# A two-layer graph network: rest edges dealt out 350 to a partition instead of 392 per run, with a pipelined row-making stage

## The edit

Rest edges are numbered through all runs, and each partition scans 350 consecutive ones, whichever run they come from. For this `draw_rest` writes each run's compacted list to memory, works out for each partition where its 350 begin in up to three runs, reads three stretches back by indirect DMA and merges them. Runs that go on across a partition's edge are mended by the carry, with a mask of its own. The stage that makes rows gets two output buffers in PSUM; VectorE only evacuates in it. Taking apart follows it for groups 0 and 1 and moves into slots 1, 3 and 5 for the others. The squares' parts move from slots 0 to 4 into slots 0, 2, 4, 6 and 7, each with its own signal.

```diff
-REST = 392
+REST = 350
+LANE = REST + 1
+LIST = 416
+LEAST = REST // 2
...
+SPLIT_SLOT = {1: 2, 3: 3, 5: 4}
+SQUARE_SLOT = {0: 0, 2: 1, 4: 2, 6: 3, 7: 4}
...
+        pre_turn = ps[:, 0:2].rearrange("p a b -> p (a b)")
+        pre_out = [ps[:, 2 + 3 * i:5 + 3 * i].rearrange("p a (h c) -> p (a h) c", h=2)[:, 0:GT] for i in range(2)]
...
+            sp.wait_ge(lists_ready, 1)
+            sp.dma_start(rest_lists[0:P * LIST].rearrange("(p k) a -> p (k a)", p=P), r_bits[:, 0:LIST])\
+                .then_inc(lists_out, 16)
+            sp.dma_start(rest_lists[P * LIST:].rearrange("(p k) a -> p (k a)", p=P), r_bits[:, 0:4])\
...
+            def dense_pre(d):
+                for g in range(NG):
+                    act.wait_ge(turned, ITEM_BASE[d] + g)
+                    act.wait_ge(product, ITEM_BASE[d] + max(g - 1, 0))
+                    nc.scalar.copy(lhs[:, g % 2, :], pre_turn[:, 0:GT * P]).then_inc(copied, 1)
...
+            pool.wait_ge(lists_out, 32)
+            for i in range(3):
+                nc.gpsimd.indirect_dma_start(
+                    out=drawn[i], out_offset=None, in_=rest_lists,
+                    in_offset=bass.IndirectOffsetOnAxis(ap=laneI[:, i:i + 1], axis=0)).then_inc(lanes_in, 16)
...
+                    if a % GT == 0 and s < PAIRS:
+                        pe.wait_ge(y_parts, NG * l + a // GT + 1)
...
-                    if b == 0 and q == 0:
-                        pe.wait_ge(parts_ready, k + 1)
+                    if b == 0:
+                        pe.wait_ge(squares_ready, NG * l + q + 1)
...
+            def dense_pre(l, d, source, gate):
+
+                def turn_group(g):
+                    pe.wait_ge(copied, ITEM_BASE[d] + g)
+                    pe.wait_ge(gate, g + 1)
+                    for t in range(GT):
+                        m = nc.tensor.transpose(pre_turn[:, t * P:(t + 1) * P],
+                                                source[:, (g * GT + t) * F:(g * GT + t + 1) * F], ident[:])
+                    m.then_inc(turned, 1)
+
+                pe.wait_ge(evac, EVAC_BASE[d])
+                if l == 1:
+                    pe.wait_ge(scales_ready, NG)
+                turn_group(0)
+                for g in range(NG):
+                    if g + 1 < NG:
+                        turn_group(g + 1)
+                    pe.wait_ge(copied, ITEM_BASE[d] + g + 1)
+                    pe.wait_ge(evac, EVAC_BASE[d] + max(g - 1, 0) * EVAC[d])
+                    for t in range(GT):
+                        m = nc.tensor.matmul(pre_out[g % 2][:, t, :], lhs[:, g % 2, t * P:(t + 1) * P],
+                                             weights[:, W_PRE[l]:W_PRE[l] + 2, :].rearrange("p a f -> p (a f)"),
+                                             start=True, stop=True)
+                    m.then_inc(product, 1)
...
+            def split_rows(g):
+                take_apart(tiles(Y[:], g), tiles(MEAN, g), g, 0)
+                dve.sem_inc(y_parts, 1)
...
+                link(v.tensor_scalar(lane_at, NODE[:, 0:1], float(REST), None, ALU.mult))
+                link(v.tensor_scalar(near, ends_up_to, lane_at, None, ALU.is_le))
+                link(v.tensor_reduce(passed, near, AX.X, ALU.add))
+                link(v.tensor_tensor(far, near, ends_up_to, ALU.mult))
+                link(v.tensor_reduce(end0, far, AX.X, ALU.max))
+                link(v.scalar_tensor_tensor(far, near, OUT_OF_RANGE, ends_up_to, ALU.mult, ALU.add))
+                link(v.tensor_reduce(end1, far, AX.X, ALU.min))
+                link(v.tensor_scalar(near, ends_up_to, end1, OUT_OF_RANGE, ALU.is_le, ALU.mult))
+                link(v.tensor_tensor(near, near, ends_up_to, ALU.add))
+                link(v.tensor_reduce(end2, near, AX.X, ALU.min))
+                link(v.scalar_tensor_tensor(base, passed, float(LIST), lane_at, ALU.mult, ALU.add))
+                for i, end in enumerate((end0, end1, end2)):
+                    link(v.scalar_tensor_tensor(lane_start[:, i:i + 1], base, float(i * LIST), end,
+                                                ALU.add, ALU.subtract))
+                link(v.tensor_scalar(lane_start, lane_start, 0.0, float(P * LIST + 4 * P - LANE), ALU.max, ALU.min))
+                link(v.tensor_copy(laneI, lane_start))
...
+                dve.wait_ge(lists_out, 32)
+                dve.wait_ge(lanes_in, 16 * 3)
+                j, late = r_k[:, 0:LANE], r_mask[:, 0:LANE]
+                left = base
+                for block, end in zip(drawn[1:], (end1, end2)):
+                    link(v.tensor_tensor(left, end, lane_at, ALU.subtract))
+                    link(v.tensor_scalar(late, j, left, None, ALU.is_ge))
+                    link(v.copy_predicated(drawn[0], late, block))
+                link(v.tensor_scalar(r_bits[:, 0:REST], drawn[0][:, 0:REST], 4095, None, ALU.bitwise_and))
+                link(v.tensor_scalar(rest_idx[:], r_bits[:, 0:REST], float(NT * P - 1), None, ALU.min))
...
-                    if s < NG:
-                        square_parts(s)
-                        if s == NG - 1:
-                            dve.sem_inc(parts_ready, 1)
+                    if s in SPLIT_SLOT:
+                        split_rows(SPLIT_SLOT[s])
+                    if s in SQUARE_SLOT:
+                        square_parts(SQUARE_SLOT[s])
+                        dve.sem_inc(squares_ready, 1)
...
-                    v.tensor_tensor(tiles(C[:], g), acc[:, :, 0:F], over_n(V_BPRE[l], GT), ALU.add)\
-                        .then_inc(evac, 1)
-                    v.tensor_copy(tiles(Y[:], g), acc[:, :, F:2 * F]).then_inc(evac, 1)
-                    dve.wait_ge(evac, g * EVAC[d] + (EVAC_BASE[d] + EVAC[d]))
-                    dve.sem_inc(rows_ready, 1)
-                    take_apart(tiles(Y[:], g), tiles(MEAN, g), g, 0)
+                    made = pre_out[g % 2]
+                    v.tensor_copy(tiles(Y[:], g), made[:, :, F:2 * F]).then_inc(rows_ready, 1)
+                    v.tensor_tensor(tiles(C[:], g), made[:, :, 0:F], over_n(V_BPRE[l], GT), ALU.add)\
+                        .then_inc(evac, EVAC[d])

                 evacuate(d, split)
-                dve.sem_inc(y_parts, 1)
+                dve.wait_ge(rows_ready, NG * (l + 1))
+                open_scan(main, looped=False)
+                split_rows(0)
+                split_rows(1)
```

More of the change, by code:

```diff
@@ L113 @@
 SCANNED = [range(s * REST // NSLOT, (s + 1) * REST // NSLOT) for s in range(NSLOT)]
+SPLIT_SLOT = {1: 2, 3: 3, 5: 4}
+SQUARE_SLOT = {0: 0, 2: 1, 4: 2, 6: 3, 7: 4}
+for _s, _g in SPLIT_SLOT.items():
+    assert _s + 2 <= _g * GT // 2
+for _s, _g in SQUARE_SLOT.items():
+    assert (0, _g) not in [u for _t in range(_s + 1) for u in UNITS[_t]]
 SUM, EXTREME = 0, 1
@@ L161, in gnn_kernel @@
         rest_rows = nc.dram_tensor("rest_rows", [P * STEPS, 1], I32).ap()
+        rest_lists = nc.dram_tensor("rest_lists", [P * LIST + 4 * P, 1], I32).ap()
         saved_idx = nc.dram_tensor("saved_idx", [P, STEPS + 2 * WIN], I32).ap()
@@ L207, in gnn_kernel @@
         runm = sb("runm", [P, 3, P])
+        lanem = sb("lanem", [P, 2, P])
         cin = sb("cin", [P, 2, P + 1])
@@ L248, in gnn_kernel @@
         o += P * PT // 2
+        upper = rowsf[:, o:o + P]
+        o += P
         assert o <= 2 * WIN * F
@@ L311, in gnn_kernel @@
         half_up, half_down, last_k, run_first = (tiny[:, i:i + 1] for i in (34, 35, 33, 32))
+        run_count, carried, lane_whole = (tiny[:, i:i + 1] for i in (42, 43, 44))
+        ends_up_to = lanem[:, 0, :]
+        lane_start = slices[:, 0:3]
+        laneI = slices.bitcast(I32)[:, 4:7]
         at = [cf[:, i * STEPS:(i + 1) * STEPS] for i in range(4)] + \
@@ L318, in gnn_kernel @@
         r_kI, r_int0, r_int1, r_bits, r_mask = (t.bitcast(I32) for t in at[7:12])
+        drawn = [t.bitcast(I32)[:, 0:LANE] for t in (r_load, r_open, r_head)]
         r_shift = histf[:, 0:P]
@@ L369, in gnn_kernel @@
         parts_ready = sem("parts_ready")
+        squares_ready = sem("squares_ready")
         summed = sem("summed")
@@ L377, in gnn_kernel @@
         rest_in = sem("rest_in")
+        upper_made = sem("upper_made")
+        lists_ready = sem("lists_ready")
+        lists_out = sem("lists_out")
+        lanes_in = sem("lanes_in")
         rest_ends = sem("rest_ends")
@@ L802, in main_scan @@
                 k = 2 + l
-                act.wait_ge(y_parts, l + 1)
+                act.wait_ge(y_parts, NG * l + 1)
                 load_block(0, 0)
@@ L868, in _ @@
             for l in range(2):
-                dense(f"pre{l}")
+                dense_pre(f"pre{l}")
                 main_scan(l)
@@ L926, in _ @@
             gather_chunks(1)
+            nc.gpsimd.memset(upper, 1.0).then_inc(upper_made, 1)
+            pool.wait_ge(upper_made, 1)
+            nc.gpsimd.affine_select(out=upper, in_=upper, compare_op=ALU.is_ge, fill=0.0,
+                                    base=0, pattern=[[1, P]], channel_multiplier=-1).then_inc(upper_made, 1)
```

(82 more changed lines are left out.)

5 lines of the change are left out of this document (removed).

## The program it belongs to

```python
xi = x @ W_pre[:Fin]; xj = x @ W_pre[Fin:]
h = xi[dst] + xj[src] + b_pre
mean = segment_sum(h, dst, N) / degc
std = sqrt(relu(segment_sum(h * h, dst, N) / degc - mean * mean) + EPS_VAR)
mx = segment_max(h, dst, N); mn = segment_min(h, dst, N)
agg = concatenate([mean, mx, mn, std])
out = concatenate([x, agg, agg * amp, agg * att]) @ W_post + b_post
return out @ W_lin + b_lin           # twice, each with a layer norm and a residual
```

## Baseline

| what | value |
|---|---|
| time, median of 3 runs | 2262.95 us (2244.24 to 2269.78) |
| profiled execution, own time beside its span | 2262.23 us, span 2260.4 us |
| busy: TensorE matmul, VectorE, GpSimd, ScalarE | 1513.3, 1562.9, 918.4, 423.6 us |
| mean granted TensorE clock | 0.852 |
| 700 to 740 us (first slots of layer 0): VectorE, TensorE busy | 36.71 and 25.75 us of 40 |
| 1000 to 1200 us (middle slots of layer 0): VectorE, TensorE busy | 141.89 and 155.61 us of 200 |
| 1455 to 1465 us, then 1465 to 1475 us (start of layer 1's slots): VectorE busy | 9.28 and 0.18 us of 10 |

### One profiled run, no edit

The page is one execution under the profiler, slowest core; times in us unless marked ns, Lnnn a source line. Parts: engine busy times, 40 slices in busy tenths (PEclk is TensorE's granted clock), DMA queues, the critical chain, the costliest instruction groups (busy, mean ns, idle before and its releaser), DMA issues.

```text
span 2260.4 us, 31367 instructions
## 1 busy us (share of the span) xinstructions
PE 1513.3 (67%) x11438; PEld 1090.5 (48%) x11438; DVE 1562.9 (69%) x3801; ACT 423.6 (19%) x972; POOL 918.4 (41%) x922
## 2 busy tenths in 40 slices
PE   0277777679855777777778636447777877877454
PEld 0166767668733545545545523324455554545322
DVE  7899999680279766667677646776766776666547
ACT  3366666300110010010011001100010010100001
POOL 4300000040016655655655652156655656656440
PEclk9879888889976888999989868868989998989677
DMA  4233333134233554555555431245555565554320
GB/s 115 84 129 133 131 138 133 78 124 162 85 103 115 191 187 157 194 199 182 178 182 189 156 122 37 94 133 179 187 179 185 184 198 183 186 172 162 134 93 25
DMA packets 120197, 327.57 MB, mean 145 GB/s; under 512 B 22112, under 2 KB 73648, under 8 KB 119694
## 3 DMA queue, kind: packets, MB, share of 16 engines
q1 hardware_dynamic: 66288, 157.37, 20.0%
q10 hardware_dynamic: 23470, 105.20, 13.0%
q0 software_dynamic: 30320, 63.55, 9.4%
HBM read 172.94 MB, written 153.12 MB: 144 GB/s over the span
## 4 chain that ended last, share of the span: by engine, by line
DVE 33%; PE 30%; another core or an unknown queue 13%; issue 9%; DMA 7%; ACT 5%; POOL 2%; ACTq 1%; DVEq 0%; POOLq 0%
PE ps L1028 15%; DVE accs L1929 5%; DVE scanned L1964 5%; PE ps L1138 5%; DVE accs L1911 4%; DVE scanned L1960 4%; DMA counts<-A 3%; ACT A L695 3%; PE ps L1150 2%; PE ps L1121 2%; PE ps L1275 2%; DMA A<-counts 2%; PE ps L1053 2%; PE ps L1235 1%
## 5 line engine op out<-in xcount | busy, mean ns | idle before, releaser
L973 POOL DMA_INDIRECT scanned<-table,rest_idx x784 | 791.9, 1010 | 773.7 <-DVE scanned L1960 323.9
L1028 PE MATMUL ps<-big,A 125*128 125x128 bf16 (+1 forms) x7500 | 759.7, 260 | 64.4 <-issue 31.0
L1028 PEld LDWEIGHTS ps<-big,A 125*128 125x128 bf16 x7500 | 624.8, 104 | 202.6 <-issue 74.5
L1138 PE MATMUL ps<-S,big 126*128 126x500 bf16 (+1 forms) x1050 | 283.8, 416 | 257.9 <-DVE accs L1929 146.5
L1929 DVE TENSOR_TENSOR accs<-accs,ps 128x1000 f32<-128x1000 f32 (+1 forms) x154 | 166.7, 1082 | 303.2 <-remote 198.0
L1138 PEld LDWEIGHTS ps<-S,big 126*128 126x128 bf16 x1050 | 102.3, 109 | 388.0 <-DVE accs L1929 172.3
L1960 DVE SCALAR_TENSOR_TENSOR scanned<-scanned,rest_neg 128x128 f32<-128x128 f32 x784 | 269.9, 344 | 9.6 <-DMA scanned<-table,rest_idx 6.9
L1964 DVE SCALAR_TENSOR_TENSOR scanned<-scanned,rest_neg 128x128 f32<-128x128 f32 x784 | 269.7, 344 | 0.0
L1911 DVE TENSOR_TENSOR accs<-accs,ps 128x1000 f32<-128x1000 f32 (+1 forms) x154 | 165.6, 1075 | 0.1
L1150 PE MATMUL ps<-S,lift 128*128 128x500 bf16 (+1 forms) x350 | 104.3, 376 | 89.5 <-DVE accs L1911 44.2
L1053 PE MATMUL ps<-scanned 128*128 128x150 bf16 x1050 | 116.6, 255 | 66.2 <-DVE scanned L1524 55.9
(11 more groups left out here) (327 smaller groups left out, 1403.9 us busy)
## 6 DMA issues: line engine op xcount, KB each, us to landing
rest_history<-scanned SPq DMA_DIRECT2D x112, 896.0 KB
A<-counts ACTq DMA_DIRECT2D x75, 800.0 KB
S<-picks SPq DMA_DIRECT2D x60, 640.0 KB
picks<-S ACTq DMA_DIRECT2D x25, 800.0 KB
counts<-A ACTq DMA_DIRECT2D x25, 800.0 KB
scanned<-table,rest_idx POOLq DMA_INDIRECT x784
table<-Y SPq DMA_DIRECT2D x10, 320.0 KB, 2.5
S<-picks SPq DMA_DIRECT2D x10, 160.0 KB
```

The lines of the kernel that those rows point to most:

```text
L973: nc.gpsimd.indirect_dma_start(out=rows[:, w, s, :], out_offset=None, in_=tables[1 + l], in_offset=bass.IndirectOffsetOnAxis(ap=rest_idx[: ...
L1028: m = nc.tensor.matmul(acc[:, bank, 0:width], A[0:NB, slot, a, :], XS[0:NB, a, c, 0:width], start=a == 0 and c == 0, stop=a == NT - 1 and ...
L1138: m = nc.tensor.matmul(ps[:, bank + h, 0:len(blocks) * NB], XS[0:NB + 1, a, c, 0:F], pick[0:NB + 1, part % RING, 0:len(blocks), a % PART, ...
```

## On the chip

The kernel now needs 4.7% less time.

| | before | after |
|---|---|---|
| time, median of 10 runs each | 2263.52 us (2244.24 to 2270.13) | 2154.01 us (2147.86 to 2170.59) |
| span of the profiled execution | 2260.4 us | 2158.2 us |
| busy: TensorE, VectorE, GpSimd | 1513.3, 1562.9, 918.4 us | 1485.3, 1528.5, 840.3 us |
| mean granted TensorE clock | 0.852 | 0.865 |

The ratio is 0.9531, with a 95% interval of 0.9499 to 0.9563: 106 us of 2263.5 are gone, about three times the 36 us that were forecast. VectorE's busy time fell by 34 us alone, so 68 of the 102 us of span are idle time that VectorE no longer has.

A forecast was written before the change was run, and what follows sets the result against it. The prediction took TensorE and VectorE to bind each other in the slots, with GpSimd's gathers giving nothing of their own. It summed 2263 - 22 (scan) - 16 (stage) + 2 (drawing) = 2227 us, range 2190 to 2252.

The forecast's parts named there:

- The scan's rows, -22 us: VectorE's two scan lines, about 203 us of the chain: leaving out 42 of 392 rows a layer takes 10.7% away, 22 us.
- The stage, -16 us: Pipelined row stage: mostly moves work; two squares moved to slots 6 and 7, under TensorE's sums, save 8 us a layer.
- The drawing, +2 us: VectorE's list work: perhaps 25 us more, hidden in its 81.4 us wait for TensorE, but for some 2 us near the start.
- The strongest way to the other side, 2293 us,: Drawing outruns its wait by 20 us, moved parts delay first sums 5 us a layer, TensorE swallows scan's gain; slower: 0.05.

## Review

### Why the change gained three times what was forecast

**The main cause.** The change leaves out 84 of 784 indirect gathers, and it is the gathers, not the scan operations that use the rows, that cost the time. With 42 gathers a layer added to the changed kernel, into a tile that nothing reads, it took 2270.12 us, 0.9975 of what the kernel before took on the same chip (2277.19 us): the whole gain of the smaller row count was gone. With the scan's VectorE work given back instead, and the gathers left out, it took 2152.69 us, 0.9507 of 2261.25 us on its chip: nothing was lost. That is (0.9975 - 0.9531) x 2263.5 = 100 us for 84 gathers, 1.2 us each. It is what the row count is worth as a whole: with 392 rows put back and all else of the change kept, the kernel took 2255.49 us, 0.9972 of 2261.25 us.

**How a gather costs time.** The slots are a conversation: TensorE lifts, VectorE folds, TensorE selects. In runs of back-to-back gathers TensorE's signals came late: 117 of 335 by over 2 us within such runs in the kernel before, 2 of 69 outside them. VectorE's and ScalarE's own signals did not. In one episode four operations of TensorE, which by their rows ended within 5 us of each other, were all signalled within 0.24 us, once the gathers paused; VectorE and ScalarE stood idle for it. With 294 of the 700 gathers left out, a run was 1.95 gathers long in the mean, beside 7.1, no signal of a lift came over 3 us late (19 in the changed kernel, 35 before), and the kernel took 1986.18 us, 0.8726. That the count of gathers sets the time is shown by adding and by leaving out. That late signals are the way is argued from the events in eight traces, which go with the count; no run holds signals back by other means. Whether it is GpSimd's issuing or the gathers' own transfers that hold them was not tried and stays open. Nor can the trace tell a signal sent late from a product written late: the ends of matrix products in it are modelled. The Trainium skill ("Perfetto Trace Analysis", Tensor Engine Instruction) says so too: the end is estimated from the instruction's size, and the semaphore is pushed once PSUM has acknowledged the writes. The trace agrees in that a row's end and its event lay 8.9 us apart in that episode (955.62 and 964.47 us).

Point by point:

- **The scan's rows, -22 us.** This is the step that failed. The forecast took the two scan lines' 9% of the chain (203 us) times 10.7%, and put GpSimd's gathers at nothing, since GpSimd waits for VectorE. The row count was worth 100 us, and it was the gathers' 100 us. The 22 us were charged to the wrong engine: VectorE's share measured as nothing clear of noise, and it has idle time in the slots to take it from (ahead of its minimum, `take_low`, 272.9 us in the changed kernel, 214.1 us with the work given back). That GpSimd waits was right, 323.9 us for VectorE's scan in the trace before. But its gathers slowed the others while it worked. The profile before had the sign of it, unread: 13% of the chain at "another core or an unknown queue", in a program with one core, and 198.0 us of the idle time ahead of `take_low` ended by "remote", the profile's name for a releaser that it doesn't know.
- **The stage, -16 us.** The forecast took 16 us from two groups' squares, moved to slots in which TensorE does sums. With the old stage put back at 350 rows the kernel took 2167.71 us, 0.9576 beside 0.9531: 10 us, with overlapping intervals. With 392 rows put back instead, stage and drawing together were worth 6 us. The sum was of the right order, two of its readings were not right. TensorE was forecast to limit the stage with 4.65 us a group. It does hold the stage's chain, from 1378.39 to 1393.59 us in layer 1, but with 2.16 us for a group's products; the 4.65 us were those of the first group alone, at a granted clock of 0.50. And VectorE's 13.19 us of idle time were put down to the first rows' landing. They ended with the first selecting product, which waited 20.8 us for the load of `picks`; the changed stage still ends on that load, with 8.46 us of it. That work moved into the first slots costs something there fits the trace: in layer 0 the changed kernel's lead over the one before went from 5.4 us in slot 0 to 8.4 us in slot 4 and 0.8 us in slot 10. No run tells what the two moved squares gave.
- **The drawing, +2 us.** It was forecast to hide under VectorE's wait of 81.4 us for TensorE's sums, and VectorE still waits 79.5 us there. No run tried it alone.
- **The clock.** The mean granted clock rose from 0.852 to 0.865 and might be taken for a cause of its own. It goes with the gathers: with VectorE's work given back it stayed at 0.866, with the gathers added it fell to 0.851, and with 294 left out it was 0.894. With the gathers added, TensorE once stood idle for 7.10 us behind a late signal; its next six selecting products took 2.68 us at a granted clock of 0.50 (the lower level, 1.2 GHz), where six took 1.44 us at 1.00 some 10 us earlier. So a part of the gathers' price is paid in slower products behind the waits. No run separates that part.
- **The strongest way to the other side, 2293 us,** needed the drawing to outrun its wait; it came nowhere near. No way to a much shorter time was named.

So of the 106 us, 100 are the rows' gathers and 6 the stage and the drawing. Both are differences of the same three ratios and add up by their making.

### What to carry to other kernels

Before the price of an operation is taken from its own line, look for idle time that ends on nothing named ("remote", "an unknown queue") and set the recorded semaphore changes beside the ends of the producers: where signals bunch up, ask which other engine was busy until just then. A stream of small indirect gathers next to a tight exchange of two engines is priced by leaving some out and by adding some that nobody reads, not by its engine's slack. Work for an engine that idles in the same exchange may be free, as 42 scan rows a layer were here.

### What the runs showed of the hardware

- 42 gathers a layer that nothing waits for but GpSimd lengthened the changed kernel from 0.9531 to 0.9975 of the time before, by 4.7% of its own time. Twelve further stores of 896 KB, 10.8 MB beside the 5.5 MB of those gathers (84 of 64 KB), made no difference that the intervals tell (0.9531 and 0.9547). So the bytes moved alone don't explain it.
- The cost is not even: 1.2 us a gather from 700 to 784, 0.62 us a gather from 406 to 700. In the kernel that left some out, runs of back-to-back gathers were 1.95 long in the mean, beside 7.1 in the changed kernel and 8.63 before; counted over all slots, only 2 of 207 signals of TensorE in such runs came over 2 us late, beside 97 of 365 and 124 of 379. The runs' length and the count changed together here, so which of them counts is open.
- Only TensorE's signals were late. In the kernel before, VectorE's 1115 and ScalarE's 72 recorded signals within runs of gathers came within 0.01 us of their operations' ends, and VectorE's 154 minima, 1082 ns in the mean, took at most 1197 ns.
- The Trainium skill ("Trainium Architecture — The Big Picture", What this means for kernel authors) calls the engines independent processors, and SBUF's engine side and DMA side unable to contend. Read as a rule of costs, it would price the gathers that nobody reads at nothing; they cost 100 us. The measurement decides, though it doesn't say that SBUF is where they meet.
